# Causal attention: the score matmuls of two head groups issued as two streams balanced by streamed columns, the third unit ahead of the last values

### What does this kernel compute?

```python
# layer 1 (layer 3 is of the same form, with biases)
q, k, v = (packed[:, :, 0], packed[:, :, 1], packed[:, :, 2])
q = q / jnp.sqrt(jnp.asarray(D, dtype=q.dtype))
attention = jnp.einsum('bhtd,bhkd->bhtk', q, k)
mask = jnp.where(qpos - kpos >= 0, 0.0, NEG_INF)
attention = attention + mask[None, None]
activation = jax.nn.softmax(attention, axis=-1)
x = jnp.einsum('bhtk,bhkd->bhtd', activation, v)
...
# every layer
xn = _layernorm(x, axis=-1)
s = attention(xn)        # retention in layer 0, a gated scan in layer 2
g = _silu(experts(xn))
x = x + s * g
```

### Which lines change?

The generators `fill` and `unit` now yield the number of columns that the matmul just issued streams. `both` takes a range of fills and a range of units, chains each into one stream, and issues next from the stream that has fewer streamed columns so far, with 64 added per matmul; at a tie, as at the start of each call, the fill goes first. A step calls `both` once for each stretch between two of TensorE's blocks. Fills keep their place against the blocks: 0-1, 2-4, 5-6, 7, 8-10. Units were 0-1, 2-4, 5-6, 7, 8-9 and are now 0-2, 3-4, 5-6, 7, 8-9. The matmuls, the semaphores, the banks and the other engines' programs are the same.

```diff
-                    yield
+                    yield length
...
             def both(st, n):
-                of_a = fill(st, n) if st.has["A"] else iter(())
-                of_b = unit(st, n) if st.has["B"] and n < NU else iter(())
-                left = True
-                while left:
-                    left = next(of_b, of_b) is None
-                    left = (next(of_a, of_a) is None) or left
+            def both(st, fills, units):
+                streams = [iter(()), iter(())]
+                if st.has["A"]:
+                    streams[0] = chain.from_iterable(fill(st, n) for n in fills)
+                if st.has["B"]:
+                    streams[1] = chain.from_iterable(unit(st, n) for n in units)
+                streamed = [0, 0]
+                while streams[0] or streams[1]:
+                    k = 0 if streams[0] and (not streams[1] or streamed[0] <= streamed[1]) else 1
+                    columns = next(streams[k], None)
+                    if columns is None:
+                        streams[k] = None
+                    else:
+                        streamed[k] += columns + P // 2
...
             for st in steps:
-                for n in range(NF):
-                    both(st, n)
-                    if n == 1 and st.has["O"]:
-                        values_last(st)
-                    if n == 4 and st.has["M"]:
-                        stage_m(st)
-                    if n == 6 and st.has["B"]:
-                        values_first(st)
-                    if n == 7 and st.closes_pair:
-                        stage_o(st)
+                both(st, range(0, 2), range(0, 3))
+                if st.has["O"]:
+                    values_last(st)
+                both(st, range(2, 5), range(3, 5))
+                if st.has["M"]:
+                    stage_m(st)
+                both(st, range(5, 7), range(5, 7))
+                if st.has["B"]:
+                    values_first(st)
+                both(st, range(7, 8), range(7, 8))
+                if st.closes_pair:
+                    stage_o(st)
+                both(st, range(8, NF), range(8, NU))
                 if st.has["B"]:
                     values_second(st)
```

More of the change, by code:

```diff
@@ L6 @@
 from contextlib import ExitStack, contextmanager
+from itertools import chain
 import numpy as np
@@ L1320, in fill @@
                           start=False, stop=False)
-                yield
+                yield heads * P
                 pe.matmul(blocks[:, :, length - P // 2:length], ident_half[half, 1, :],
                           later_half[half, 1, 0:heads, P // 2:P], start=False, stop=True).then_inc(at_scores_a, 1)
-                yield
+                yield heads * P // 2
             def unit(st, n):
@@ L1346, in unit @@
                     keys(0, h, 0, True)
-                    yield
+                    yield SEQ
                     blocks = banks[:, bank, 0:P].unsqueeze(1)
@@ L1351, in unit @@
                         keys(1, h, 0, True)
-                        yield
+                        yield 3 * P
                         keys(3, h, 384, False)
+                        yield P
                     else:
                         keys(2, h, 0, True)
-                        yield
+                        yield 2 * P
                         keys(2, h + 1, 256, False)
-                    yield
+                        yield 2 * P
                     blocks = banks[:, bank, :].rearrange("p (a c) -> p a c", c=P)[:, 0:4:3 if kind == "y" else 2, :]
@@ L1362, in unit @@
                           start=False, stop=False)
-                yield
+                yield count * P // 2
                 pe.matmul(blocks, ident_half[half, 1, :], earlier_half[half, 1, 0:count, :], start=False, stop=True)\
                     .then_inc(at_scores, 1)
-                yield
-            def both(st, n):
-                of_a = fill(st, n) if st.has["A"] else iter(())
-                of_b = unit(st, n) if st.has["B"] and n < NU else iter(())
-                left = True
-                while left:
-                    left = next(of_b, of_b) is None
-                    left = (next(of_a, of_a) is None) or left
+                yield count * P
+            def both(st, fills, units):
[12 more added lines that the diff above has]
+                        streamed[k] += columns + P // 2
             def stage_m(st):
```

### Where does the old version spend its time?

One profiled execution on the slowest core, in us unless ns is written; L12 is line 12 of the kernel. 1 busy time (PEld: TensorE's weight loads), 2 busy tenths in 40 slices (PEclk: granted clock), 3 DMA queues, 4 the chain that ended last, 5 costly groups with the idle time before them and its releaser, 6 DMA issues.

```text
span 1035.4 us, 18648 instructions
## 1 busy us (share of the span) xinstructions
PE 771.9 (75%) x6144; PEld 519.6 (50%) x6145; DVE 649.3 (63%) x1119; ACT 429.3 (41%) x938; POOL 313.2 (30%) x454
## 2 busy tenths in 40 slices
PE   3868877345097888999975556879753799999984
PEld 3446444243057887555545336756332565555432
DVE  3612566767672434788754642455787878888678
ACT  3312222151025464676755103342344117777653
POOL 2511444425710102454201471176512021111001
PEclk9889999757668989999985777995675959999998
DMA  9944000002740301333150014220420362222001
GB/s 337 326 134 128 16 13 13 13 16 76 261 99 22 99 22 43 80 81 80 43 113 0 31 51 140 68 65 25 111 79 16 146 170 57 56 55 55 3 0 41
DMA packets 73457, 82.42 MB, mean 80 GB/s; under 512 B 11200, under 2 KB 57024, under 8 KB 73152
## 3 DMA queue, kind: packets, MB, share of 16 engines
q1 hardware_dynamic: 65888, 64.22, 21.5%
q0 software_dynamic: 7520, 17.58, 5.8%
HBM read 47.30 MB, written 34.08 MB: 79 GB/s over the span
## 4 chain that ended last, share of the span: by engine, by line
PE 54%; DVE 23%; issue 8%; POOL 5%; ACT 5%; DMA 3%; ACTq 1%; SPq 1%; DVEq 0%; POOLq 0%
PE banks L1389 7%; PE banks L1342 6%; PE banks L1314 5%; POOL rows_in L803 4%; PE banks L1718 4%; PE banks L1725 3%; PE banks L628 2%; PE banks L889 2%; PE banks L1319 2%; PE banks L373 2%; PE banks L1861 2%; PE banks L1364 2%; PE banks L1854 2%; PE banks L2160 2%; DVE arena L1916 1%
## 5 line engine op out<-in xcount | busy, mean ns | idle before, releaser
L1505 DVE TENSOR_REDUCE arena<-banks 128x1 f32<-128x384 f32 (+3 forms) x352 | 206.1, 637 | 53.2 <-PE banks L1322 50.0
L1599 ACT ACTIVATE arena<-banks 128x512 f32<-128x512 f32 x320 | 177.0, 598 | 82.2 <-PE banks L1364 73.2
L1314 PE MATMUL banks<-arena 56*128 56x384 bf16 (+3 forms) x512 | 134.4, 328 | 28.1 <-DMA arena<-k_rows 26.0
L1342 PE MATMUL banks<-arena 56*128 56x384 bf16 (+3 forms) x512 | 121.5, 308 | 8.3 <-ACT arena L1599 5.6
L803 POOL DMA_INDIRECT rows_in<-xn,slots x80 | 83.7, 1046 | 78.6 <-DVE slots L756 38.9
L1319 PE MATMUL banks<-masks 64*128 64x128 bf16 (+2 forms) x352 | 92.3, 262 | 0.0
L813 POOL DMA_INDIRECT arena<-rows_out,slots x80 | 82.1, 1027 | 22.4 <-issue 22.1
L1389 PE MATMUL banks<-arena 128*18 128x512 f32 (+3 forms) x1024 | 88.4, 440 | 0.0
L1364 PE MATMUL banks<-masks 64*128 64x256 bf16 (+1 forms) x320 | 80.6, 252 | 0.0
L1342 PEld LDWEIGHTS banks<-arena 56*128 56x128 bf16 x512 | 42.0, 94 | 67.0 <-ACT arena L1599 50.5
L1322 PE MATMUL banks<-masks 64*128 64x64 bf16 (+2 forms) x352 | 75.2, 214 | 0.0
(11 more groups left out here) (292 smaller groups left out, 1694.2 us busy)
## 6 DMA issues: line engine op xcount, KB each, us to landing
arena<-q_rows SPq DMA_DIRECT2D x32, 224.0 KB
arena<-k_rows SPq DMA_DIRECT2D x32, 224.0 KB
rows_out<-arena POOLq DMA_DIRECT2D x22, 256.0 KB, 3.1
arena<-in_L_ffn_W SPq DMA_DIRECT2D x16, 256.0 KB, 3.2
rows_in<-zeros SPq DMA_DIRECT2D x1, 3072.0 KB, 18.4
q_rows<-arena SPq DMA_DIRECT2D x8, 384.0 KB, 2.4
k_rows<-arena SPq DMA_DIRECT2D x8, 384.0 KB, 3.6
arena<-rows_in SPq DMA_DIRECT2D x12, 256.0 KB, 3.2
```

The costliest lines, as they stand in the source:

```text
L1314: pe.matmul(banks[:, bank, g * length:(g + 1) * length], stack_q[rows_at, h, qt * P:(qt + 1) * P], stack_k[rows_at, h, 0:length], start=(g ...
L1342: pe.matmul(banks[:, bank, col:col + SEQ - kt * P], stack_k[rows_at, h, kt * P:(kt + 1) * P], stack_q[rows_at, h, kt * P:SEQ], start=start ...
L1505: dve.tensor_reduce(neg_max[:, st.t % 2, first:first + heads, qt], banks[:, bank, 0:heads * length].rearrange("p (g l) -> p g l", g=heads) ...
L1599: act.activation(to, scores, ACT.Exp).then_inc(at_exp, 1)
```

### How long did it take before?

| | |
|---|---|
| median of 3 runs | 1035.44 us (1035.26 to 1037.04) |
| the profiled execution: time, span | 1037.08 us, 1035.4 us |
| mean granted TensorE clock | 0.84 |
| TensorE busy | 771.9 us (75%) |
| VectorE busy | 649.3 us (63%) |
| ScalarE busy | 429.3 us (41%) |
| VectorE's reductions of the fills (L1505), busy | 206.1 us, 352 of them |
| ScalarE's exponentials of the units (L1599), busy | 177.0 us, 320 of them |

### What was expected?

The prediction took TensorE to bound attention, with VectorE close behind. Savings of 0.1, 0.14 and 0.1 to 0.15 us made 0.35 to 0.4 us a step, about 10 us over 28 full steps: 1026 us, range 1017 to 1035.

### Did it help?

Slower: a run takes 0.68% more time than it did.

| | before | after |
|---|---|---|
| median of 5 runs each | 1035.58 us (1035.26 to 1037.04) | 1043.07 us (1040.35 to 1045.43) |
| the profiled execution's span | 1035.4 us | 1043.7 us |
| mean granted TensorE clock | 0.84 | 0.836 |
| TensorE busy | 771.9 us | 772.9 us |
| VectorE's reductions of the fills: busy, idle ahead of them | 206.1, 53.2 us | 204.5, 62.5 us |

The changed kernel is slower by 0.7%: ratio 1.0068, 95% interval 1.0052 to 1.0085. The forecast was 1026 us, so it is off in sign.

What follows compares the result with a forecast made beforehand.

Steps and rivals of the forecast that it cites:

- TensorE bounds attention: In attention, TensorE is the bound, busy 24.7 of 25 us; with VectorE at 84%, only part of its saving reaches the end.
- the wait that the prediction looked for at a step's start: Behind stage_o, fill 0 waits for VectorE; the first stretch takes 1.43 us instead of 1.04, and that 0.39 us stays.
- The waits given back: Across a step, VectorE is close behind TensorE, so some waits return and cut the saving; no separate size given.
- The room left for VectorE: Per step, VectorE needs 6.9 us, so a step shortened from 8.16 to 7.8 us still leaves it room.
- First stretch: At a step's start, unit 2 fills the gap beside 2,176 columns of fills against 1,408 of units, saving 0.1 us a step.
- Second stretch: Beside fills 2-4, unit 2 leaves the longer side (units 2,304 columns against fills 2,048), saving 0.14 us a step.
- The rest: In the remaining stretches of a step, better interleaving saves 0.1 to 0.15 us a step.
- The way to a slower kernel that was named: At a step's start, unit 0 behind waiting fill 0 loses 0.34 us, 14 times: 1040 us without balance gain; slower had chance 0.11.

### Why was the prediction wrong?

The prediction took TensorE as the bound of attention and forecast a saving of about 10 us, as each stretch between two of TensorE's blocks would cost its longer stream. Measured were 7.5 us more.

**The main cause.** Fills are the score matmuls whose banks VectorE reduces, units those whose banks ScalarE reads; a pipeline step issues eleven fills and ten units. In one stretch of each step, between the transpose of the row maxima and the first part of the values, two fills (5 and 6) wait until VectorE has reduced the fills whose banks they overwrite. TensorE starts its matmuls in program order, so whatever stands behind a waiting matmul waits too, though it uses the other half of the rows. The old loop issued unit 5 and unit 6's first matmul ahead of fill 6, and the units ran inside the wait. The streams balance columns and know of no waits: they issued fill 6 ahead of all of unit 6. Fill 6 starts 0.06 us behind VectorE's reduction in both kernels, but from its start to the first values it is now 0.60 us instead of 0.35: 0.25 us a step, 0.50 in a pair of steps, which grew by 0.49 (16.00 to 16.49). The whole stretch grew from 1.07 to 1.51 us; the other 0.19 is time saved in other stretches that turned into a longer wait here. Fill 7 and its reduction came later, and VectorE's idle time in a pair grew by 0.46 us. With this one stretch put back to the old loop the changed kernel took 1036.53 us beside 1036.08 of the kernel before, no difference; with the streams in this one stretch alone the kernel before took 1043.13 us, the whole loss. With unit 5 put back ahead of fill 5 and unit 6 left behind fill 6, the stretch still took 1.50 us and the kernel 1042.84. The Trainium skill, "TensorE: Matmul & The Clock Gate", section "The mechanism", says that matmuls start and end in strict program order. The trace agrees as far as the starts go: unit 6's matmul stands at 466.04 us, behind fill 6's at 465.92.

**The step that failed: TensorE bounds attention, as it is busy 24.7 of 25 us, with VectorE at 84%, so that only some waits are given back.** The busy share was read rightly, and what followed from it was not. TensorE was busy because units filled the time in which the next fill's bank was not free. In the kernel before, fill 6 started 0.06 us after VectorE had read its bank (462.78 and 462.84 us), and so did fill 5; VectorE already set when they could start. So the wait that the prediction looked for at a step's start alone stood in a second place, hidden by the order that the change undid. The waits given back were the term that was mis-sized: they were larger than the gain. The room left for VectorE was also reckoned from a step of 8.16 us, which is the longer of the two kinds; the other takes 7.83 us (467.20 to 475.03), so the mean is 8.00.

**First stretch (fills 0-1), 0.1 us a step from the third unit.** It gave nothing. In steps not behind the division of the output it takes the same 1.04 us, with one more unit in it. Behind that division, from the second values to the last, it grew by 0.11 us: fill 0's wait stayed, as forecast, and units now stood behind it.

**Second stretch (fills 2-4), 0.14 us a step.** It gave 0.10 us a step.

**The rest, 0.1 to 0.15 us a step from better interleaving.** The last stretch (fills 8 to 10) did give 0.29 us in every second step, 0.15 a step, since fill 9 is now issued ahead of unit 9, which waits for an exponential (fill 9 at 468.13 us, unit 9 at 468.75; before, fill 9 at 465.50 stood behind unit 9 at 465.42); that is the same rule working the other way. The stretch of fills 5 and 6 lost 0.44 us a step. This term failed, and with it the sum.

**The way to a slower kernel that was named: the fill goes first at a step's start and holds unit 0 behind its wait, 1040 us.** The kind of loss was right, the main place was not, so that its time came near is chance. At the place named the loss is there but smaller, 0.11 us in every second step instead of 0.34. With ties given to the unit, so that unit 0 goes first again, the kernel still took 1042.84 us; the pair fell by only 0.12 us. And with the third unit put back to its old place it took 1042.92 us, so that move is not the cause either.

**Where the expected gain went.** With the losing stretch put back, the second and last stretches are still shorter by 0.49 us a pair, and the time is that of before: of this, 0.38 went into the stretch of fills 5 and 6 (1.26 us against 1.07, twice a pair), where the fills meet VectorE's reductions earlier and wait, and about 0.1 into the wait at a step's start. With reductions over half of the columns in both kernels the changed order is 5.0 us faster (1027.18 against 1032.18 us), though its fills 5 and 6 still start 0.06 us behind the reductions. So the gain on TensorE is real, about half of the forecast, and is worth nothing while VectorE's reductions free the banks at the present pace. The Trainium skill, "TensorEngine Tiling (Array Packing)", section "PSUM Bottleneck", warns that packing speeds up TensorE but not the emptying of its banks; here that holds: fills 5 and 6 start 0.06 us behind the reductions that empty their banks, with VectorE at 84% before the change.

Not settled is the 0.6 us between the 6.9 us of the 14 pairs (28 full steps) and the 7.5 us measured. The two profiled executions lie 8.3 us apart; from the first to the last fill of the two runs of attention they differ by 6.7 us (228.6 to 232.2 and 126.1 to 129.2 us), and 1.0 us of the rest lies ahead of the first fill, where the kernels are the same.

### What carries over to other kernels?

Where one in-order engine feeds two streams that wait for different engines, order them by what each waits for, and only then by length: independent work goes ahead of the matmul that will wait. Before taking a high busy share as proof that the engine is the bound, look up when the next buffer came free; if its user starts right behind that (0.06 us here), the consumer already sets the pace, and a tighter order turns into a wait. Balance a stretch only if the engine that empties its banks has slack there.

### What did the runs show of the hardware?

A matmul that waits for a bank stops also those behind it that use the other half of the rows: in the changed kernel with unit 5 ahead of fill 5, the stretch took 1.50 us with unit 6 behind fill 6, and 1.26 us with unit 6's first matmul ahead of it. A fill that waited for VectorE started 0.06 us after the reduction's end, in 25 of 28 full steps of both kernels. Halving the columns of VectorE's reductions took 38% off their mean time (637 to 397 ns), not half.
